# Paired query products, a hinted loop, and a constant addition in front of each gather on GpSimd

## The diff under test

The query weights of two heads are now one product with 128 output rows, so the eight query products of a window become four, in one slot, with one copy of all 128 partitions on ScalarE and without their two fences. Odd heads of a pair lie on the upper 64 partitions; the tables hold keys and values swapped for odd heads so that they meet. The load of h1 counts on a semaphore of its own. The main loop is made for each engine alone with a hint on its back edge. In front of each of the 32 gathers of a window GpSimd adds a constant tile to itself, 128 partitions by 3 x 128 numbers in float32, into a tile that nobody reads; it waits only for the addition before it.

```diff
--- before.py
+++ after.py
@@ -45,6 +45,7 @@
 ED, WD = 4, 6
 ATT_GROUPS = 4
 ATT_SLOTS = (9, 22, 35, 48)
+ATT_HEADS = ((0, 2), (1, 3), (4, 6), (5, 7))
...
@@ -56,6 +57,7 @@
 TILES = T // GROUP
 GATHERS = PICKED * TILES
 LUMP = 4
+PAUSE = 3
...
@@ -171,6 +173,7 @@
         pick_p = sb("pick_p", [P, GROUP], F32)
         fence_t = sb("fence_t", [P, 4], F32)
         order_p = sb("order_p", [P, GROUPS + 1], F32)
+        pause_t = sb("pause_t", [P, PAUSE, P], F32)
...
@@ -260,7 +263,7 @@
         kv_c = sb("kv_c", [P, HEADS, T], F32)
         xnT_c = sb("xnT_c", [C, T], F32)
         h1_c = sb("h1_c", [P, C], F32)
-        qT = sb("qT", [C, HEADS, T], F32)
+        qT = sb("qT", [P, HEADS // 2, T], F32)
...
@@ -347,18 +351,22 @@
 
 
             def order_tables(lo, hi):
-                with sp.Fori(lo, hi) as h:
-                    for kv, tab in enumerate((keys_v, vals_v)):
-                        for j in range(CJ):
-                            for i2 in range(NI):
-                                sp.dma_start(
-                                    tab_d[h, j * CI:(j + 1) * CI].rearrange(
-                                        "i (g i2) d -> i g i2 d", i2=NI)[:, :, i2, kv * C:(kv + 1) * C],
-                                    tab[h, j, :, :, i2, :]).then_inc(S["tab_w"], 16)
+                with sp.Fori(lo // 2, hi // 2) as pair:
+                    for x in range(2):
+                        h = sp.snap(2 * pair + x)
+                        for kv, tab in enumerate((keys_v, vals_v)):
+                            at = (kv + x) % 2 * C
+                            for j in range(CJ):
+                                for i2 in range(NI):
+                                    sp.dma_start(
+                                        tab_d[h, j * CI:(j + 1) * CI].rearrange(
+                                            "i (g i2) d -> i g i2 d", i2=NI)[:, :, i2, at:at + C],
+                                        tab[h, j, :, :, i2, :]).then_inc(S["tab_w"], 16)
 
             for g in range(PICKED):
                 for kv, tab in enumerate((keys_table, values_table)):
-                    sp.dma_start(pick_d[g][:, kv * C:(kv + 1) * C],
+                    at = (kv + DENSE + g) % 2 * C
+                    sp.dma_start(pick_d[g][:, at:at + C],
                                  tab[(DENSE + g) * NUM_KV:(DENSE + g + 1) * NUM_KV, :]).then_inc(S["tab_w"], 16)
...
@@ -469,7 +477,7 @@
                     sp.wait_ge(S["res_ok"], c + 1)
                     sp.dma_start(out[bass.ds(c, 1)].rearrange("a t c -> (a t) c"), res[:, :]).then_inc(S["out_w"], 16)
                 if Ld:
-                    sp.dma_start(h1_c[:, :], h1_d[bass.ds(at, 1)].rearrange("a t c -> (a t) c")).then_inc(S["c_in"], 16)
+                    sp.dma_start(h1_c[:, :], h1_d[bass.ds(at, 1)].rearrange("a t c -> (a t) c")).then_inc(S["h1_in"], 16)
...
@@ -570,6 +578,7 @@
                 if not Tl:
                     return
                 pool.wait_ge(S["gidx_ok"], t + 1)
+                ones = triT[:, None, :].to_broadcast([P, PAUSE, P])
                 for q in range(GROUPS):
                     h, first = q // (GROUPS // PICKED), q % (GROUPS // PICKED) * LUMP
                     if q > 1:
@@ -582,6 +591,8 @@
                         S["order_ok"], 1)
                     for n in range(first, first + LUMP):
                         at = h * TILES + n
+                        wait(pool, S["pause_ok"], GATHERS * t + at)
+                        g.tensor_tensor(pause_t[:, :, :], ones, ones, ALU.add).then_inc(S["pause_ok"], 1)
                         g.indirect_dma_start(picks[:, h, n, :], None, pick_d[h],
                                              bass.IndirectOffsetOnAxis(gidx[:, par, at:at + 1], 0)).then_inc(
                             S[f"pick{h}_in{n // LUMP}"], 16)
...
@@ -775,33 +786,30 @@
                     last.then_inc(S["rows_tr"], 1)
 
             def attend(s, c):
-                for q, at in ((0, 1), (1, 5)):
-                    if s == at:
-                        if q == 0:
-                            pe.wait_ge(S["c_in"], 48 * (c + 1))
-                            wait(pe, S["res_ok"], c)
-                        else:
-                            pe.wait_ge(S["q_ok"], 2 * c + 1)
-                        fence(XC[:, 0:1])
-                        for h in range(4):
-                            last = mm(XC[0:C, h * T:(h + 1) * T], wq_t[:, (4 * q + h) * C:(4 * q + h + 1) * C],
-                                      xnT_c[:, :], start=True, stop=True)
-                        last.then_inc(S["q_mm"], 1)
+                if s == 1:
+                    pe.wait_ge(S["c_in"], 32 * (c + 1))
+                    wait(pe, S["res_ok"], c)
+                    for pair in range(HEADS // 2):
+                        last = mm(XC[:, pair * T:(pair + 1) * T], wq_t[:, 2 * pair * C:2 * (pair + 1) * C],
+                                  xnT_c[:, :], start=True, stop=True)
+                    last.then_inc(S["q_mm"], 1)
                 for hg, base in enumerate(ATT_SLOTS):
                     n = ATT_GROUPS * c + hg
                     if s == base - 1:
                         if hg == 0:
-                            pe.wait_ge(S["q_ok"], 2 * c + 2)
+                            pe.wait_ge(S["q_ok"], c + 1)
                         else:
                             pe.wait_ge(S["attT_ok"], n)
-                        for h in range(2):
-                            last = mm(XC[:, 256 + h * C:256 + (h + 1) * C], kv_c[C:P, 2 * hg + h, :],
-                                      wo_f[C:P, 2 * hg + h, :], start=True, stop=True)
+                        lo = C - hg % 2 * C
+                        for x, h in enumerate(ATT_HEADS[hg]):
+                            last = mm(XC[:, 256 + x * C:256 + (x + 1) * C], kv_c[lo:lo + C, h, :],
+                                      wo_f[lo:lo + C, h, :], start=True, stop=True)
                         last.then_inc(S["vo_mm"], 1)
                     if s == base:
                         pe.wait_ge(S["vo_mm"], n + 1)
-                        for h in range(2):
-                            last = mm(XC[:, h * T:(h + 1) * T], qT[:, 2 * hg + h, :], kv_c[0:C, 2 * hg + h, :],
+                        lo = hg % 2 * C
+                        for x, h in enumerate(ATT_HEADS[hg]):
+                            last = mm(XC[:, x * T:(x + 1) * T], qT[lo:lo + C, h // 2, :], kv_c[lo:lo + C, h, :],
                                       start=True, stop=True)
                         last.then_inc(S["att_mm"], 1)
...
@@ -971,11 +979,9 @@
                     a(rowsT[:, n * 1024:(n + 1) * 1024], XAb[:, :], ACT.Copy).then_inc(S["rows_c"], 1)
 
             def attend(s, c):
-                for q, at in ((0, 3), (1, 7)):
-                    if s == at:
-                        act.wait_ge(S["q_mm"], 2 * c + q + 1)
-                        a(qT[:, 4 * q:4 * q + 4, :], XC[0:C, :].rearrange("p (h t) -> p h t", h=4), ACT.Copy).then_inc(
-                            S["q_ok"], 1)
+                if s == 3:
+                    act.wait_ge(S["q_mm"], c + 1)
+                    a(qT[:, :, :], XC[:, :].rearrange("p (h t) -> p h t", h=HEADS // 2), ACT.Copy).then_inc(S["q_ok"], 1)
...
@@ -1457,7 +1463,7 @@
                 if s == 63:
 
                     dve.wait_ge(S["o_mm"], c + 1)
-                    dve.wait_ge(S["c_in"], 48 * (c + 1))
+                    dve.wait_ge(S["h1_in"], 16 * (c + 1))
                     wait(dve, S["out_w"], 16 * c)
                     v.tensor_tensor(res[:, :], h1_c[:, :], XC[:, 384:384 + C], ALU.add).then_inc(S["res_ok"], 1)
...
@@ -1494,7 +1500,7 @@
         window(t, t % 2, (t - 4) // 2, True, True, True, True, False, False)
     window(8, 0, 2, True, True, True, True, True, False)
 
-    with eng.Fori(4, B // 2 - 1) as i:
+    with eng.bass.Fori(4, B // 2 - 1, engines=bass.OrderedEngineSet([eng.engine]), hint_back_edge=True) as i:
         window(2 * i + 1, 1, i - 2, True, True, True, True, True, True)
         window(2 * i + 2, 0, i - 1, True, True, True, True, True, True)
```

More of the change, by code:

```diff
@@ L291, in tower @@
         shifted_ok high_ok resid_ok mid_ok low_ok hot_ok tree_step
-        pair_eq pair_mul fold_step spread_ok relay_mm gidx_ok gweight_ok order_ok gmm gkv_ok gkv_w
-        rows_tr rows_c rows_w c_in q_mm q_ok
+        pair_eq pair_mul fold_step spread_ok relay_mm gidx_ok gweight_ok order_ok pause_ok gmm gkv_ok gkv_w
+        rows_tr rows_c rows_w c_in h1_in q_mm q_ok
         att_mm vo_mm vo_ok masked_ok nmax_ok aexp_ok rsum_ok att_ok att_tr attT_ok o_mm res_ok out_w
@@ L326, in _ @@
             sp.dma_start(wq_t[:, :], Wq).then_inc(S["loads_q"], 16)
-            sp.dma_start(wo_f[C:P], Wo_ffn.rearrange("(h d) n -> d h n", h=HEADS)).then_inc(S["loads_q"], 16)
+            for lo in (0, C):
+                sp.dma_start(wo_f[lo:lo + C], Wo_ffn.rearrange("(h d) n -> d h n", h=HEADS)).then_inc(S["loads_q"], 16)
             sp.dma_start(pkq[0:C], Wq_pk).then_inc(S["loads_q"], 16)
```

(4 more changed lines are left out.)

## The program it belongs to

```python
q = (x @ Wq).reshape(b, n, HEADS, DIM) * DIM ** (-0.5)
kv_scores, indices = _pk(x, Wq_pk, pk_keys)          # top 16 of 64 x 64 keys, per head
ind = indices + offsets[None, None, :, None]
k = jnp.einsum('bnhk,bnhkd->bnhd', kv_scores, keys_table[ind])
v = jnp.einsum('bnhk,bnhkd->bnhd', kv_scores, values_table[ind])
sim = jnp.einsum('bihd,bjhd->bhij', q, k)            # causal, then softmax
out = jnp.einsum('bhij,bjhd->bhid', attn, v)         # transposed and reshaped, then
return out @ Wo
```

## The kernel as it stood

| what | value |
|---|---|
| time, median of 3 runs | 12266.77 us (12249.56 to 12274.53) |
| the profiled execution's own time | 12239.81 us |
| its span in the trace | 12238.1 us |
| TensorE busy | 11178.2 us (91%) |
| VectorE busy | 10579.6 us (86%) |
| ScalarE busy | 5946.0 us (49%) |
| GpSimd busy | 4909.1 us (40%) |
| mean of a gather on GpSimd (L585, 4096 of them) | 1043 ns |
| mean of a one-element addition on GpSimd (L581, 1024) | 364 ns |
| starts of three windows' first addition on GpSimd | 6001.91, 6091.92, 6179.89 us |
| TensorE waits for the load of h1 (h_c) at slot 1 | 127.2 us in 66 waits |

### Profiler output for the unedited kernel

How to read it: one execution, slowest core, us unless ns; L and a number is a source line. 1 busy time by engine, 2 the same in 40 slices (tenths; PEclk the granted TensorE clock), 3 DMA queues, 4 the chain that set the end, 5 groups by cost and what they waited for, 6 DMA issues and landing times. The chain is left out here.

```text
span 12238.1 us, 228041 instructions
## 1 busy us (share of the span) xinstructions
PE 11178.2 (91%) x48572; PEld 6308.8 (52%) x49515; DVE 10579.6 (86%) x45616; ACT 5946.0 (49%) x13853; POOL 4909.1 (40%) x5410
## 2 busy tenths in 40 slices
PE   6379999999999999999999999999999999999997
PEld 5244555555555555555555555555555555555554
DVE  2499999998999999998999999899998999999962
ACT  1134555555555555554555555555555555555553
POOL 5454343443434444343443434344343434434320
PEclk9999999999999999999999999999999999999997
DMA  4144445454454444445444444544454454444441
GB/s 112 31 111 118 121 116 125 111 123 112 115 125 115 127 111 124 117 113 122 115 125 113 122 113 116 125 114 122 116 124 112 115 126 114 126 111 124 112 115 36
DMA packets 1401545, 1390.69 MB, mean 114 GB/s; under 512 B 680451, under 2 KB 1256424, under 8 KB 1350632
## 3 DMA queue, kind: packets, MB, share of 16 engines
q1 hardware_dynamic: 1258984, 1089.28, 35.9%
q0 software_dynamic: 141056, 284.50, 9.2%
HBM read 1188.55 MB, written 202.13 MB: 114 GB/s over the span
## 5 line engine op out<-in xcount | busy, mean ns | idle before, releaser
L1133 DVE SCALAR_TENSOR_TENSOR W<-ps,E 128x512 f32<-128x512 f32 x6144 | 4195.0, 683 | 1057.5 <-PE ps L691 498.4
L585 POOL DMA_INDIRECT scratch_s<-pick_d,gidx x4096 | 4272.1, 1043 | 1171.0 <-issue 1076.1
L890 ACT ACTIVATE E<-ps 128x512 f32<-128x512 f32 x6144 | 3536.8, 592 | 2072.0 <-PE ps L686 1942.2
L702 PE MATMUL ps_o<-W,table_s 128*128 128x512 f32 x8192 | 4190.0, 596 | 4.1 <-ACT E L890 0.6
L581 POOL TENSOR_TENSOR order_p<-order_p 128x1 f32<-128x1 f32 x1024 | 372.9, 364 | 5455.4 <-DVE gidx L1436 5415.5
L686 PE MATMUL ps<-scratch_s,sel_s 128*128 128x512 bf16 x6074 | 2317.4, 382 | 241.9 <-issue 113.1
L691 PE MATMUL ps<-scratch_s,sel_d 128*128 128x512 bf16 x5271 | 2025.2, 384 | 153.8 <-DVE W L1133 136.3
L702 PE MATMUL ps_o<-W,scratch_s 128*128 128x512 f32 x4096 | 2094.5, 596 | 0.2
L716 PEld LDWEIGHTS ps_g<-gweight,scratch_s 128*128 128x128 f32 x8192 | 1396.6, 195 | 1308.4 <-issue 1241.0
L702 PEld LDWEIGHTS ps_o<-W,table_s 128*128 128x128 f32 x8192 | 1567.9, 191 | 571.6 <-issue 68.0
L691 PEld LDWEIGHTS ps<-scratch_s,sel_d 128*128 128x128 bf16 x6144 | 757.3, 123 | 1368.1 <-DVE W L1133 803.5
(11 more groups left out here) (243 smaller groups left out, 13564.8 us busy)
## 6 DMA issues: line engine op xcount, KB each, us to landing
scratch_s<-rows_d SPq DMA_DIRECT2D x3072, 128.0 KB, 5.1
table_s<-tab_d SPq DMA_DIRECT2D x256, 1024.0 KB
scratch_s<-tab_d SPq DMA_DIRECT2D x128, 1024.0 KB, 5.5
rows_d<-rowsT_s SPq DMA_DIRECT2D x128, 768.0 KB
scratch_s<-pick_d,gidx POOLq DMA_INDIRECT x4096
kv_c<-kv_d SPq DMA_DIRECT2D x128, 512.0 KB
kv_d<-kv_out SPq DMA_DIRECT2D x192, 256.0 KB
kv_d<-kv_g SPq DMA_DIRECT2D x128, 128.0 KB, 1.9
```

Of the source, the lines that this page charges most:

```text
L585: g.indirect_dma_start(picks[:, h, n, :], None, pick_d[h], bass.IndirectOffsetOnAxis(gidx[:, par, at:at + 1], 0)).then_inc(S[f"pick{h}_in{ ...
L702: mm(PO[:, :], table_of(j), W[:, j % WD, :], start=c == 0, stop=c == CHUNKS - 1).then_inc(S["pv_done"], 1)
L890: a(E[:, j % ED, :], PS[j % PSN][:, :], ACT.Exp).then_inc(S["exp_ready"], 1)
L1133: v.scalar_tensor_tensor(W[:, j % WD, :], PD[j % PDN][:, :], float(TOPK), E[:, j % ED, :], op0=ALU.is_lt, op1=ALU.mult).then_inc(S["weight ...
```

## Expected

TensorE was taken to bound the kernel. Late gathers made a window 93.6 us, 4.6 more than 89.0, so some 120 windows added 550 us to 12267: 12820 us forecast, range 11900 to 13450.

## Timing with the edit

The kernel now needs 9.1% more time.

The changed kernel takes 13387.59 us (median of 8 runs, 13364.64 to 13396.56), beside 12265.89 us before: a ratio of 1.0909, with a 95% interval of 1.0897 to 1.0921. It is slower by 1122 us.

A forecast was written before the change was run, and what follows sets the result against it.

The forecast's parts named there:

- that sum: Window length with late gathers: 47.5 + 32 x 0.86 + 18.6 = 93.6 us, 4.6 more than 89.0.
- a delay of GpSimd alone, 0.16 us a gather: GpSimd's small additions average 0.36 instead of 0.20 us, some stretched to 1.44; 0.16 to 0.2 us added per gather.
- The price of an addition: GpSimd's addition before each gather: two operands read in turn at 0.8 ns an element, 384 elements, 0.81 us.
- The delay of a gather: Net time added before each of GpSimd's 32 gathers: about 0.86 us, against 0.72 allowed before TensorE waits.
- 0.81 less 0.15: Addition price on GpSimd, less the shrinking of the gap before a gather from 0.30 to 0.15 us; given as 0.68.
- its 18.6 us: End of a window on TensorE, from the last lump of gathers to the next start: 18.6 us.
- The 2.5 us that a gather takes to land: Time for a GpSimd gather to land before TensorE can take it, about 2.5 us, included in the 47.5.
- The mechanism that was forecast: Additions delay GpSimd's gathers beyond 0.72 us each, so TensorE waits for them; 4.6 us a window, 550 us in all.
- 300 us together: TensorE savings from fewer query products and fences, no h1 wait and perhaps a shorter step back: some 2.5 us a window.
- 11960 us if the additions cost nothing on the path: Strongest opposing case: additions under 0.72 us net make no gather late and savings stay; about 11960 us; faster given 0.36.

## Review

### Why the prediction was right in the sign and wrong in the cause

**The main cause.** The kernel works in windows, one per block of 128 tokens, each of 64 slots. The changed kernel is slower because the additions of GpSimd hold up VectorE, and VectorE then holds up TensorE. Unchanged VectorE instructions with two operands in SBUF went from 679 to 972 ns and from 687 to 1117 ns (128x1024 uint16), and one of 40 numbers from 196 to 1236 ns. Each of the 854 long ones among the 128x1024 instructions ended 0.56 us after the end of an addition. The stretch of a window in which VectorE does most of them (slots 21 to 38) grew from 22.33 to 29.45 us, and TensorE's waits for the weights that VectorE computes for the dense heads grew from 136 to 997 us. Without the additions the kernel took 11954 us, so they cost 1433 us. With additions only in front of the first 12 gathers of a window, which run in that stretch, it took 13103 us, that is 1149 of them, while TensorE waited 68 us in all for gathers.

**It is the reading that collides with two-operand instructions.** With a memset of 859 ns in place of each addition of 835 ns, these instructions took 677 and 754 ns: nearly undisturbed, and the rest of the 754 belongs to one instruction of a window that stands behind another one that waits. The Trainium skill (SBUF — State Buffer, section "Who interferes with whom") says this: a VectorE instruction with two SBUF inputs contends with a GpSimd instruction that reads SBUF, "not with one that only writes it". The traces agree on both halves (972 and 1117 ns beside additions, 677 and 754 beside memsets). A GpSimd instruction that reads a single operand was not tried. The normalisation of 128x64 numbers, a tensor_scalar with one such operand, took 310 ns before, 1215 with the additions and 1288 with the memsets. By the Trainium skill (SBUF — State Buffer, the same section) a VectorE instruction in a 2-port mode contends with GpSimd; these times would fit it, but no trace here shows whether the normalisation runs in such a mode.

**The step that failed: where the time would be lost.** The prediction had GpSimd fall behind with its gathers, so that TensorE waits for them, and put a window at 93.6 us by that sum; one in the trace after the change lasted 97.3. After the change TensorE waited 143 us in all for gathers, 81 more than before. The gathers were not late, because VectorE had made TensorE later still: in that window the last gather was issued at 6088.12 us, and TensorE took the last four from 6096.74 on. The prediction had a sign of the collision in its rows: a one-element addition on GpSimd, at 6018.61, stretched from 0.19 to 1.44 us, so that it ended at 6020.05. VectorE's timeline of the kernel before has two instructions with two operands just there, which end at 6020.00:

```profile
6018.18 1.82 DVE L1418 TENSOR_TENSOR hot_s<-hot_s 128x1536 uint16<-128x1536 uint16 x2
```

It booked this as a delay of GpSimd alone, 0.16 us a gather; after the change these small additions had a mean of 208 ns instead of 364, and VectorE did the waiting. The other direction, GpSimd holding VectorE, had no term, although VectorE was busy for 21.28 of 22.33 us in that stretch and had no room.

**The size.** 550 us were forecast and 1122 measured. The time lies inside the stated range of 11900 to 13450 us, and the direction was right, but by luck: another cost than the one forecast made it so. The price of an addition was well estimated: 0.81 us from two operands read in turn, 0.835 measured. The delay of a gather was not: 0.86 us in the sum, 0.76 measured after the change (GpSimd's 32 gathers took 69.3 us in one window after the change and 45.0 in one before), as the extra 0.16 to 0.2 us for stretched small additions did not come. The sum has two small slips as well: 0.81 less 0.15 is 0.66 and not 0.68, and its 18.6 us sets a mean window of 89.0 us against rows of one of 90.0, which give 19.6; with both put right it yields 4.0 us a window and some 480 us. The 2.5 us that a gather takes to land had no row; after the change it was 2.9 us. The term that was missing is 1149 us from the first twelve additions of a window, and 335 us from the others.

**The mechanism that was forecast exists, but it was covered.** With the memsets, which leave VectorE's long instructions alone, TensorE waited 931 us for gathers and the kernel took 13212 us, 1257 more than with nothing in front of the gathers. That is above the forecast time of 12820 us too, because a wait has a price behind it: after one of 3.65 us the granted clock was 0.54 for 6.9 us, near the lower level of 1.2 GHz, and a pair of product passes with the table took 1.91 us there, beside 1.02 us. Over that run the clock was 0.951 instead of 0.992, and TensorE was busy for 511 us more. So two costs of like size lay on parallel paths: 1149 us by the first twelve additions alone, 1257 by the memsets, and not their sum but 1433 with all the additions. That the kernel pays about the one that comes later is the reading that fits these three. With all 32 additions moved in front of gathers 13 to 28 of a window, two before each, the 128x1024 instructions of VectorE recovered (688 ns) and the kernel still took 13674 us, with 1096 us of waits for gathers.

**The savings.** The prediction gave the paired products, the separate load and the hinted loop 300 us together, and 11960 us if the additions cost nothing on the path. With the additions left out the kernel took 11954 us, 0.9753 of the kernel before (0.9737 to 0.977). In its trace the query products fell from 296.5 to 154.7 us, their fences (43.1 us) and the wait for h1 (127.2 us) are gone, and a wait of 57.6 us for keys and values stands in place of the latter. How much of it the hint alone gave was not tried.

### What to carry to other kernels

An instruction put on an idle engine is not free if a busy engine has to wait for it, as VectorE's two-operand instructions did here for GpSimd's additions (679 to 972 ns): before placing work that reads SBUF on GpSimd, list what VectorE does in that very stretch, and count its two-operand instructions as ones that will wait. Then look for the second bound: when one delay is removed, another of like size may stand behind it, as here, where taking away the collision but not the delay still left 1257 us. Over the whole run an addition cost on average 96 us in each of the first twelve places of the window (1149 / 12) and 17 us in each of the twenty others (335 / 20), so the same instruction can be put where it costs little.

### What the runs showed of the hardware

- GpSimd's float32 addition of 128x384 took 835 ns and one of 128x1 about 190 ns undisturbed. From these two an element is estimated at 1.68 ns ((835 - 190) / 383), twice the 0.8 ns estimated for the one-operand select; if an addition has no fixed part it is 2.17 ns (835 / 384), and no third size was run.
- A VectorE addition of 40 numbers can take 1.4 to 1.5 us beside GpSimd's additions, and 0.19 us without them. The 107 long ones of 128 began 0.51 to 0.61 us before the recorded start of an addition and ended 0.07 us after its end: the wait goes by GpSimd's instruction, not by the size of VectorE's own, and what starts first by the records does not tell which one waits.
- A long record of VectorE need not be that instruction's own wait. With write-only memsets the candidate additions of 128x40 took 326 ns instead of 194 and a reciprocal of 128x2 242 instead of 148; every record that grew by more than 150 ns over its median without additions is that of a tensor_scalar or overlaps one in front of it that waits.
